# A decoder layer on one core: its two phases written as one unrolled block, with part of the second set among the slots of the first

**Profile.** One profiled execution on the slowest core, in us unless ns is written; L12 is line 12 of the kernel. 1 busy time (PEld: TensorE's weight loads), 2 busy tenths in 40 slices (PEclk: granted clock), 3 DMA queues, 4 the chain that ended last, 5 costly groups with the idle time before them and its releaser, 6 DMA issues.

```text
span 1095.5 us, 16247 instructions
## 1 busy us (share of the span) xinstructions
PE 1009.2 (92%) x5408; PEld 801.9 (73%) x5408; DVE 631.6 (58%) x1344; ACT 480.5 (44%) x1059; POOL 403.5 (37%) x367
## 2 busy tenths in 40 slices
PE   6878999899899686889999999999999999999995
PEld 4666777677677464668888788888788888788884
DVE  4576788678578653544644465544565544553344
ACT  4565667666566550224442334432334432333330
POOL 2566668757947645013111123112132111121112
PEclk9988999999999897689999999999999999999998
DMA  6955675756764910023222135221234222242200
GB/s 232 236 149 147 184 178 148 202 145 170 212 156 129 321 45 39 29 86 127 86 87 87 58 112 195 86 86 57 86 136 171 86 65 79 83 167 87 91 25 38
DMA packets 44845, 134.29 MB, mean 123 GB/s; under 512 B 5232, under 2 KB 5360, under 8 KB 41968
## 3 DMA queue, kind: packets, MB, share of 16 engines
q1 hardware_dynamic: 44784, 133.52, 40.4%
HBM read 104.14 MB, written 25.17 MB: 118 GB/s over the span
## 4 chain that ended last, share of the span: by engine, by line
PE 57%; DVE 2%; ACT 1%; issue 0%; POOL 0%; POOLq 0%; DVEq 0%
PE pg L943 17%; PE pu L943 16%; PE pd L943 16%; PE px L943 5%; PE px L949 2%; DVE stats L1166 1%; DVE x2T_lo L1152 0%; DVE x L1160 0%; DVE fin L1160 0%; ACT x2T_hi L1072 0%; POOL rstd L1266 0%; DVE x L1173 0%; ACT e L1088 0%; DVE mv L1169 0%; DVE emax L1180 0%
## 5 line engine op out<-in xcount | busy, mean ns | idle before, releaser
L1287 POOL TENSOR_TENSOR g_lo<-gated,g_hi 128x512 fp32r<-128x512 f32 x64 | 82.8, 1294 | 461.6 <-ACT g_hi L1113 461.6
L496 ACT ACTIVATE prob<-prob,nmax 128x512 f32<-128x512 f32 (+3 forms) x256 | 143.3, 560 | 98.6 <-DVE nmax L605 98.6
L605 DVE CUSTOM_DVE_ANT_0 prob<-ps,mask 128x512 f32<-128x512 f32 (+3 forms) x256 | 122.3, 484 | 81.2 <-PE ps L409 77.3
L1146 DVE TENSOR_TENSOR dn_lo<-f_raw,dn_hi 128x512 fp32r<-128x512 f32 x64 | 50.9, 796 | 124.5 <-ACT dn_hi L1068 124.5
L409 PE MATMUL ps<-ks,qs 128*128 128x256 f32 (+2 forms) x256 | 108.2, 425 | 15.3 <-DVE nmax L605 11.5
L1211 DVE SCALAR_TENSOR_TENSOR half<-th,pg 128x512 f32<-128x512 f32 x64 | 44.0, 687 | 111.4 <-ACT th L1104 111.2
L943 PE MATMUL pd<-dn_hi,g_hi 128*128 128x512 f32 x256 | 102.2, 399 | 0.1
L943 PE MATMUL pd<-dn_hi,g_lo 128*128 128x512 f32 x256 | 101.0, 395 | 0.0
L943 PE MATMUL pd<-dn_lo,g_hi 128*128 128x512 f32 x256 | 101.0, 394 | 0.0
L1104 ACT ACTIVATE th<-pg 128x512 f32<-128x512 f32 x64 | 38.2, 598 | 141.9 <-PE pg L943 141.9
L1113 ACT CAST g_hi<-gated 128x512 fp32r<-128x512 f32 x64 | 39.7, 620 | 124.9 <-DVE gated L1219 124.9
(11 more groups left out here) (147 smaller groups left out, 2274.2 us busy)
## 6 DMA issues: line engine op xcount, KB each, us to landing
f_raw<-in_w_ffn SPq DMA_DIRECT2D x64, 768.0 KB, 4.4
qs<-qk_scratch SPq DMA_DIRECT2D x64, 256.0 KB, 4.8
ks<-qk_scratch SPq DMA_DIRECT2D x64, 256.0 KB, 7.4
qk_scratch<-qk_hi SPq DMA_DIRECT2D x32, 256.0 KB, 2.0
qk_scratch<-raw SPq DMA_DIRECT2D x32, 256.0 KB, 2.0
res<-in_x SPq DMA_DIRECT2D x4, 1024.0 KB, 5.0
x_scratch<-res SPq DMA_DIRECT2D x4, 1024.0 KB, 4.0
x<-x_scratch SPq DMA_DIRECT2D x4, 1024.0 KB, 4.8
```

Of the source, the lines that this page charges most:

```text
L496: act.activation(prob[:, t % PROBS, 0:w], prob[:, t % PROBS, 0:w], ACT.Exp, bias=nmax[:, n % 2, i:i + 1], scale=-1.0, accum_out=rsum[:, n ...
L605: dve.tensor_tensor_reduce(prob[:, t % PROBS, 0:w], ps[:, t % 2, 0:w], mask[:, S - w:S], -D ** -0.5, 3e38, ALU.add, ALU.min, accum_out=nma ...
L1146: dve.tensor_tensor(dn_lo[:, j % 2, :], f_raw[:, j % NR, 2 * KT * P:], dn_hi[:, j % 2, :].bitcast(F32), ALU.subtract).then_inc(dnlo_done.s ...
L1287: pool.tensor_tensor(g_lo[:, j % 2, :], gated[:], g_hi[:, j % 2, :].bitcast(F32), ALU.subtract).then_inc(glo_done.sem, 1)
```

**Timings so far.**

- time, median of 3 runs: 1096.63 us (1095.03 to 1096.86)
- the profiled execution: its time / its span: 1097.71 us / 1095.5 us
- PE busy: 1009.2 us (92%)
- DVE, ACT, POOL busy: 631.6, 480.5, 403.5 us
- mean granted clock of TensorE: 0.964 of full
- chain that ended last: PE 57%, DVE 2%, ACT 1%
- loads and stores: 134.29 MB, mean 123 GB/s

**Task.**

```python
# x: (B=4, S=512, E=512), ctx: (4, 512, 256), 16 heads of 32, hidden 2048
q, k, v = rope(x @ Wq + bq), rope(x @ Wk + bk), x @ Wv + bv
x = layernorm(x + softmax(causal(q @ k.T / sqrt(32))) @ v @ Wo + bo)
query, key = ctx @ Wq2.T + bq2, ctx @ Wk2.T + bk2     # width 128
att = softmax(query @ key.T, axis=-1)                 # (B, 512, 512)
x = layernorm(x + einsum("bln,bmn->blm", x, att))
x = layernorm(x + (silu(x @ w_gate.T) * (x @ w_up.T)) @ w_down.T)
```

**Patch.** The two phases become one block with no hardware loop: every step of all four batches is written out. Batch 0's front (units c, t, e, a, m, u, at slots 223 to 257) is put among the slots of the last batch's attention, through the two PSUM banks `pj` of the projections. The loads for it come earlier (weights and context at slot 196, batch 0's x at 219), and the first feed-forward weights later (two chunks at slot 241, two when the last weighted sum is done). The first gate/up step `hidden(0)` stands at slot 262, ahead of batch 3's output projections (slots 267 to 270), and its other work at slots 257 to 267. PE waits for batch 0's transposed x (`t2lo_done`) and for the last row maximum there. SBUF is laid out anew. Two early splits of weights and two output projections of batch 2 stand a few slots elsewhere. The operations are the same, and so are their shapes.

```diff
-HOLD, ROTATE, ADD, SPLIT_QK = 1, 1, 3, 5
+STEPS = B * HT
+NR = 4
+ROTATE, ADD, SPLIT_QK = 1, 3, 5
 AV, RECIPS, NORMALIZE, SPLIT_O = 20, 23, 25, 26
 BEGIN, END = -29, SCORES + 24
-SPLIT_W = {(1, 0): -16, (2, 0): -8}
+SPLIT_W = {(1, 0): (-22, -20), (2, 0): (-8, -8)}
 SPLIT_LATE = {(3, 0): 5, ("o", 0): 7, ("o", 1): 11, ("o", 2): 14, ("o", 3): 16}
 LOAD_X = (10, 11, 28, 29)
 SPLIT_X = (27, 28, 34, 35)
-SPLIT_CONTEXT, CONTEXT = 232, 240
+LOAD_CONTEXT, SPLIT_CONTEXT, LOAD_X1, LOAD_F = 196, 208, 219, 241
+FIRST_GU, FIRST_HIDDEN, FIRST_DN, FIRST_STEP = 257, 262, 266, 267
+CONTEXT = [(("c", 0), 223, (6,)), (("c", 1), 224, (6,)),
+           (("t", 0), 227, (4,)), (("t", 1), 228, (4,)), (("e", 0), 229, (3,)), (("e", 1), 230, (3,)),
+           (("e", 2), 232, (3,)), (("t", 2), 233, (4,)), (("e", 3), 234, (3,)), (("t", 3), 235, (4,)),
+           (("a", 0), 236, (4,)), (("a", 1), 237, (4,)), (("a", 2), 238, (4,)), (("a", 3), 239, (4,)),
+           (("m", 0), 241, (4, 4, 4)), (("m", 1), 243, (4, 4, 4)), (("m", 2), 246, (4, 4, 4)), (("m", 3), 250, (4, 4, 4)),
+           (("u", 0), 252, (4,)), (("u", 1), 255, (4,)), (("u", 2), 256, (4,)), (("u", 3), 257, (4,))]
+BESIDE = {3: [("ctx", 0)], 4: [("c", 0)], 5: [("e", 0), ("e", 1)], 6: [("e", 2), ("e", 3)],
+          7: [("t", 0), ("t", 1)], 8: [("t", 2), ("t", 3)], 9: [("a", 0), ("a", 1)], 10: [("a", 2), ("a", 3)],
+          11: [("m", 0)], 12: [("m", 1)], 13: [("m", 2)], 14: [("m", 3)], 15: [("u", 0), ("u", 1), ("u", 2), ("u", 3)]}
...
+            if b < B - 2:
                 out.append((("o", ST * b + s), TILES * G * b + (75, 79, 91, 95)[s], (3, 3, 3, 3)))
+            elif b == B - 2:
+                out.append((("o", ST * b + s), TILES * G * b + (75, 79, 91, 93)[s], ((3, 3, 3, 3), (6, 6))[s // 2]))
...
-def attention_phase(nc, ctx, d, x1_dram, m):
...
+    p_raw, p_hi, p_lo = sb("p_raw", [P, 2, CT, DK]), sb("p_hi", [P, 2, CT, DK], F32R), sb("p_lo", [P, 2, CT, DK], F32R)
...
+    pg, pu = ctx.enter_context(nc.psum_tensor("pg", [P, S], F32)), ctx.enter_context(nc.psum_tensor("pu", [P, S], F32))
+    pd = ctx.enter_context(nc.psum_tensor("pd", [P, ST, E], F32))
...
+            if t == LOAD_CONTEXT:
+                full(sp, ("v", B * ST - 1))
+                sp.wait_ge(xlo_done, B * KT)
+                sp.dma_start(p_raw[:], d["w_ctx"]).then_inc(p_in, 16)
+                sp.dma_start(pbias[:], d["bctx"]).then_inc(p_in, 16)
+                context(0)
+            if t == LOAD_X1:
                 full(sp, ("k", GROUPS - 1))
-                load_between(sp, d, m, x1_dram)
+                features(0)
+            if t == LOAD_F:
+                sp.wait_ge(s_done, (GROUPS - 1) * TILES)
+                weights(0)
+                weights(1)
...
+        sp.wait_ge(av_done, GROUPS)
+        weights(2)
+        weights(3)
+        reload(range(1))
         sp.wait_ge(x1_done, ST * B)
         sp.dma_start(x1_dram[(B - 1) * P:B * P, :], res[:]).then_inc(x1_stored, 16)
+        reload(range(1, 2))
...
+            cols = slice(n * P, (n + 1) * P)
+            if kind == "e":
+                return [(q[:, 0, cols], k[:, 1, :]) for q, k in ((cqk_hi, cqk_hi), (cqk_lo, cqk_hi), (cqk_hi, cqk_lo))]
+            if kind == "m":
+                return [(a[:, k, cols], c[:, k, :]) for k in range(KT)
+                        for a, c in ((x1T_hi, att_hi), (x1T_lo, att_hi), (x1T_hi, att_lo))]
+            if kind in "tau":
+                src = e if kind == "a" else x
+                return [(src[:, n, k * P:(k + 1) * P], ident[:]) for k in range(KT)]
...
+        def hidden(i, u):
+            if u == 0:
+                pe.wait_ge(gulo_done, i + 1)
+                if i % HT == 0:
+                    pe.wait_ge(t2lo_done, ST * (i // HT + 1))
+                if i == 0:
+                    pe.wait_ge(max_done, SCORES)
+                else:
+                    pe.wait_ge(gate_read, i)
+            elif i:
+                pe.wait_ge(gated_done, i)
+            three((pg, pu)[u][:], KT, lambda k: (gu_hi[:, i % 2, u, k, :], gu_lo[:, i % 2, u, k, :]),
+                  lambda k: (x2T_hi[:, k, :], x2T_lo[:, k, :])).then_inc((g_full, u_full)[u], 1)
+        def down(i):
+            j = i % HT
+            if i == 0:
+                pe.wait_ge(o_done, GROUPS)
+            elif j == 0:
+                pe.wait_ge(z2_done[1], ST * (i // HT))
+            pe.wait_ge(dnlo_done, i + 1)
+            pe.wait_ge(glo_done, i + 1)
+            for s in range(ST):
+                cols = slice(s * P, (s + 1) * P)
+                mm = three(pd[:, s, :], 1, lambda k: (g_hi[:, i % 2, cols], g_lo[:, i % 2, cols]),
+                           lambda k: (dn_hi[:, i % 2, :], dn_lo[:, i % 2, :]), j == 0, j == HT - 1)
+            mm.then_inc(d_full, 1)
...
+            if t == FIRST_HIDDEN:
+                hidden(0, 0)
+                hidden(0, 1)
+        for i in range(1, STEPS):
+            hidden(i, 0)
+            hidden(i, 1)
+            if i // HT < B - 1:
+                for kind, n in BESIDE.get(i % HT, []):
+                    beside(i // HT + 1, kind, n)
+            down(i - 1)
+        down(STEPS - 1)
...
+                context_half(0)
+            for (kind, n), start, counts in CONTEXT:
+                if t == ENDS[kind, n] + 1:
+                    if kind == "c":
+                        context_move(0, n)
+                    elif kind == "e":
+                        energy_exp(0, n)
+                    elif kind in "tau":
+                        t_half(0, kind, n)
+                if kind == "c" and t == ENDS[kind, n] + 2:
+                    context_cast(0, n)
+            if t == FIRST_GU:
+                gu_half(0)
+            if t == FIRST_DN:
+                dn_half(0)
+            if t == FIRST_STEP:
+                step(0)
+        for i in range(1, STEPS):
+            step(i)
...
-                split_context()
+            for (kind, n), start, counts in CONTEXT:
+                if t == ENDS[kind, n] + 1:
+                    if kind == "e":
+                        energy_max(0, n)
+                    elif kind in "tau":
+                        t_half(0, kind, n)
+                    elif kind == "m":
+                        mixed(0, n)
+                        moments2(0, 0, x, n)
+                if kind == "e" and t == ENDS[kind, n] + 2:
+                    energy_scale(0, n)
+                if kind == "m" and t == ENDS[kind, n] + 3:
+                    normalized(0, 0, x, n)
+            if t == FIRST_GU:
+                gu_half(0)
+            if t == FIRST_DN:
+                dn_half(0)
+            if t == FIRST_STEP:
+                step(0)
+        for i in range(1, STEPS):
+            step(i)
...
-AHEAD = 2
-def tiles(turn):
-    return range(*{"first": (0, AHEAD), "loop": (AHEAD, HT + AHEAD), "last": (AHEAD, HT)}[turn])
-def feed_forward_phase(nc, ctx, d, x1_dram, out, m):
...
-        for steps in list(BESIDE.values())[2:]:
-            for kind, n in steps:
-                beside(-1, kind, n)
-        beside(-1, "u", 0)
-        slots(0, "first")
-        with pe.Fori(0, B - 1) as b:
-            slots(b, "loop")
-        slots(B - 1, "last")
...
```

More of the change, by code:

```diff
@@ L82 @@
 ENDS = {key: start + len(counts) - 1 for key, start, counts in UNITS}
[L85 to L143, removed]
@@ L146, in load_between, with bank @@
[L146 to L153, removed]
-def attention_phase(nc, ctx, d, x1_dram, m):
-    def sb(name, shape, dt=F32):
-        return ctx.enter_context(nc.sbuf_tensor(name, shape, dt))
+def bank(b, kind, n):
+    return PLACE[kind, n] % 2 if b == 0 else n % 2
@@ new lines, in program @@
+    att_hi, att_lo = sb("att_hi", [P, KT, S], F32R), sb("att_lo", [P, KT, S], F32R)
+    e = sb("e", [P, KT, S])
+    x2T_hi, x2T_lo = sb("x2T_hi", [P, KT, S], F32R), sb("x2T_lo", [P, KT, S], F32R)
+    f_raw = [sb(f"f_raw{n}", [P, 2 * KT * P + E]) for n in range(2)]
+    gu_hi, gu_lo = sb("gu_hi", [P, 2, 2, KT, P], F32R), sb("gu_lo", [P, 2, 2, KT, P], F32R)
+    th, half, gated = sb("th", [P, S]), sb("half", [P, S]), sb("gated", [P, S])
+    dn_hi, dn_lo = sb("dn_hi", [P, 2, E], F32R), sb("dn_lo", [P, 2, E], F32R)
@@ L190, in attention_phase @@
+    g_hi, g_lo = sb("g_hi", [P, 2, S], F32R), sb("g_lo", [P, 2, S], F32R)
+    f_raw += [sb(f"f_raw{n}", [P, 2 * KT * P + E]) for n in range(2, NR)]
+    fin = sb("fin", [P, ST, E])
+    sb("unused", [P, 10884])
     flat = pT[:].rearrange("p h n -> p (h n)")
@@ new lines, in program @@
+    a_full, ahi_done, alo_done = sem("a_full"), sem("ahi_done"), sem("alo_done")
+    t1_full, t1hi_done, t1lo_done = sem("t1_full"), sem("t1hi_done"), sem("t1lo_done")
+    t2_full, t2hi_done, t2lo_done = sem("t2_full"), sem("t2hi_done"), sem("t2lo_done")
+    m_full = sem("m_full")
+    raw_in = [sem(f"raw_in{n}") for n in range(NR)]
+    guhi_done, gulo_done, dnhi_done, dnlo_done = (sem(f"{n}_done") for n in ("guhi", "gulo", "dnhi", "dnlo"))
+    g_full, u_full, d_full = sem("g_full"), sem("u_full"), sem("d_full")
```

(264 more changed lines are left out.)

664 lines of the change are left out of this document (138 added, 526 removed).

**Outcome.** The edit saved 3.4% of the run time.

The changed kernel took 1059.15 us (1057.59 to 1059.78) where the kernel before took 1096.0 in the same comparison: a ratio of 0.9662, with a 95% interval of 0.9645 to 0.9679. The profiled execution of it took 1059.03 us, with a span of 1057.2 us.

What follows compares the result with a forecast made beforehand. Between the phases the kernel was taken as bound by batch 0's front running alone. 48 + 5 - 8 = 45 us off 1096.6 gave 1051 us, range 1040 to 1064.

Steps and rivals of the forecast that it cites:

- Removing the front that ran alone: Between the phases: batch 0's front, 48.2 us in which PE mostly waits for a short chain, leaves the path; 48 us gained.
- 5 us for the first gate/up step: Its 24 products fill the 3.1 us in which the output projections wait for POOL, gaining about 5 us.
- The cost in the slots: Slots 223 to 257: the front's products and transposes give some 1.5 us a slot, 52 us against about 45; 8 us added.
- The earlier loads would remove part of the waits: Score slots: earlier loads also remove part of the waits, counted within the 8 us added, with no size of its own.
- Nothing is to be had in the steady steps: Steady steps: PE is busy 238.86 of 240 us, so dropping the hardware loop gains nothing.
- The strongest way to the other side: Front units make slots wait for softmax and layer norm chains, over 2.8 us on 35 slots: about 1099 us; slower 0.02.

**Why the forecast came near, and where it was wrong.**

The forecast was 45 us off, to 1051 us; measured were 36.9 us, to 1059.15. That it is near is luck: two large errors have opposite signs, about 22 us too much for the move, and 15 us that it did not have.

**The main cause of the gain is in two parts.** About 23 us come ahead of the second gate/up step, which starts at 457.93 instead of 481.15 us. Of these, 15 us are the move of the front into the slots and of the first step ahead of the projections: with both put back behind the slots in the unrolled block, the step started at 472.9 and the kernel took 1074.22 us. The other 8 are the rest of the rewrite: 5.9 lie behind the last weighted sum, where the boundary between the phases, with a wait of 6.3 us, is gone, and 2.4 ahead of it. No run parts these further. About 15 us (13.6 measured alone) come from the place of the tiles in SBUF: the kernel before, with four 16-byte tiles declared elsewhere and nothing more, fell from 1097.79 to 1084.18 us.

**Removing the front that ran alone, 48 us, and 5 us for the first gate/up step: right.** From the last weighted sum to the second step the kernel before took 74.9 us (406.21 to 481.15), the changed one 21.4 (436.58 to 457.93): 53.6 us against a forecast of 53 (less the 30.4 us of the next paragraph, these are the 23.2 us). For the first step, which was to fill the projections' wait for POOL, there is a run of its own: with the step put back behind the projections a wait of 3.6 us returned and the time rose by 6.2 us.

**The cost in the slots, forecast as 8 us at 1.5 us a slot: wrong, and this is the step that failed.** The last weighted sum of attention, which stands behind all slots, started 30.4 us later (436.58 instead of 406.21). The 32 slots ahead of it took 43.1 us before and take 67.3 after, 2.1 each; the sixteen ahead of those grew from 21.1 to 24.9, as they took over the context projections and two of the transpose units. The forecast priced PE: 19 us of products and transposes, mostly into the idle time of a PE that was busy 56%. That figure was read from a window of 5 us; in the whole of the last sixteen slots of the kernel before, 15.0 us, PE was busy 9.99 us (67%), DVE 10.25, ACT 11.24 and POOL 11.02. And the idle time was not filled: with the front put behind the slots PE was idle 12.4 of 34.5 us, with the front among them 18.8 of 67.3. PE's busy time grew by 26.4 us and DVE's by 21.5, and the stretch by 32.8. The granted clock was 1.00 in these slots without the front, where PE waited up to 1.6 us at a time until one wait of 3.4 us at their very end. With the front it was 0.83, and fell first after a wait of 2.2 us. PE's share was thus dearer than 19 us, which priced it at full clock.

Most of PE's waits there ended on DVE. One more DVE operation of 0.7 us in each of eight units added 4.8 us to the kernel, though DVE was idle 29% of the stretch; placing units one slot farther apart added and saved nothing. The Trainium skill, in "TensorE: Matmul & The Clock Gate" under "Architectural detail: the array is 16× 32×32, not 1× 128×128", says that ScalarE and VectorE take their queue strictly in order while TensorE can only pull weight loads ahead; this trace agrees: transposes that ended at 433.2 us were copied by DVE only from 434.76, behind the split of the first gate/up weights (1.23 us), which stands ahead in its list, and PE idled 3.2 us. How the cost divides between such hand-overs, the work of DVE and the lower clock is not shown.

**The earlier loads would remove part of the waits: right in kind, and small.** A wait of 3.8 us for the load of a group's keys is gone. But with the front put behind the slots the last weighted sum started only 2.4 us earlier than in the kernel before (403.84 instead of 406.21).

**"Nothing is to be had in the steady steps": wrong.** PE was busy 238.86 of 240 us there, and that was read as the floor. Busy only says that no gap is left between products, not that each is as short as it can be. The step fell from 8.39 to 8.16 us, 63 times and in the products beside. Dropping the loop was indeed worth nothing there: the kernel with the loop and the new addresses has the same 8.16 us. The new addresses came with the SBUF layout, which the diff rewrote and the forecast did not price.

**The strongest way to the other side** was every slot waiting for the front's chains, at over 2.8 us a slot. It came a good part of that way, to 2.1. (Its time was summed wrongly: 53 us gained and 53 spent leave 1096.6 us, not 1099.)

**What to carry to other kernels.**

Before work moves into a shared stretch, read the busy time of every engine over the whole stretch, not of one over 5 us of it. Where engines hand results round within a slot, don't take idle time for room: here work priced at 19 us of PE went into a stretch in which PE was idle 12.4 us, made it 32.8 us longer, and left PE idle 18.8. Compare the spacing of back-to-back products before and after a change to the layout; a PE that is 99% busy can still hold 3%. When tiles are declared anew, keep the small ones where they leave the large operands of a product equal modulo 256 bytes (seen here for the products named below), and try it alone, as it costs one edit.

**What the runs showed of the hardware.**

The pace of fp32r products of 128x512, with a new weight tile for each, hung on the relative start of the two operands in SBUF: 227 ns where the starts differ by 0 or 256 bytes modulo 512, 233 ns where by 128 (and by 320, in the output projections of the kernel before, 24 products in 5.6 us at a clock of 1.00). In the kernel before, moving the tiles of the gate/up, down and mix products gave 13.6 us; in the changed one, shifting the tile of the down products alone cost 5.6 us. This was seen for one data type and shape; others were not tried, nor were other differences.

The Trainium skill, in "TensorE: Matmul & The Clock Gate" under "Part 2: What happens when you issue a matmul", says that PE has two independent read ports on SBUF and that loading the next weights does not take read bandwidth from the running product. No run here looks at the ports. But the operands' addresses changed the spacing by 6 ns in 227, so in these runs the spacing was not free of where the two operands lie; what they share is not shown.
